# Second half of a setup on GpSimd, a causal mask in PSUM, one more convolution on TensorE, and a new order of decoding, in a three-chunk state-space, delta-rule and feed-forward kernel

**Profile.** How to read it: one execution, slowest core, us unless ns; L and a number is a source line. 1 busy time by engine, 2 the same in 40 slices (tenths; PEclk the granted TensorE clock), 3 DMA queues, 4 the chain that set the end, 5 groups by cost and what they waited for, 6 DMA issues and landing times.

```text
span 338.8 us, 9016 instructions; the slowest of 8 cores (335.4 to 338.8 us)
## 1 busy us (share of the span) xinstructions
PE 214.7 (63%) x3748; PEld 175.1 (52%) x3748; DVE 226.1 (67%) x599; ACT 116.5 (34%) x279; POOL 17.2 (5%) x26
## 2 busy tenths in 40 slices
PE   0000111999240696527468999999899986679990
PEld 0000110998230595423267996665898753278770
DVE  4889999889899969999978856536795214200000
ACT  3853021684832303127374132048713003030000
POOL 0000001000001100040200000041000001000000
PEclk9999999999755587555979999999999999859998
DMA  7895000000000200100110003001000000100001
GB/s 134 185 272 155 0 2 1 0 2 0 2 5 1 70 2 22 33 2 0 48 48 0 3 27 106 17 2 32 5 0 2 4 4 2 31 0 2 0 2 31
DMA packets 7400, 10.62 MB, mean 31 GB/s; under 512 B 2240, under 2 KB 4160, under 8 KB 7360
## 3 DMA queue, kind: packets, MB, share of 16 engines
q1 hardware_dynamic: 7360, 10.05, 11.6%
HBM read 9.26 MB, written 0.79 MB: 30 GB/s over the span
## 4 chain that ended last, share of the span: by engine, by line
PE 51%; DVE 18%; issue 14%; ACT 5%; POOL 1%; DVEq 0%; POOLq 0%; ACTq 0%
PE ps L1745 33%; PE ps L1927 9%; DVE scr L1115 3%; DVE tab L1117 3%; PE ps L1895 3%; DVE wgu L1167 1%; DVE scr L1114 1%; DVE tab L1114 1%; DVE cv L1184 1%; PE ps L1885 1%; PE ps L1851 1%; ACT xm L1679 1%; PE ps L1740 1%; PE ps L1860 1%; PE ps L1869 1%
## 5 line engine op out<-in xcount | busy, mean ns | idle before, releaser
L1745 PE MATMUL ps<-x2T_sg,wgu 128*128 128x128 f32 x528 | 67.6, 285 | 2.6 <-ACT xT L1538 1.5
L1745 PEld LDWEIGHTS ps<-x2T_sg,wgu 128*128 128x128 f32 x528 | 64.4, 199 | 8.1 <-issue 6.5
L1760 PE MATMUL ps<-tab 128*32 128x32 f32 x384 | 6.5, 235 | 55.3 <-DVE tab L1117 54.1
L1760 PEld LDWEIGHTS ps<-tab 128*32 128x32 f32 x384 | 5.6, 147 | 56.3 <-DVE tab L1117 54.9
L1927 PE MATMUL ps<-wdn,hid 128*128 128x512 f32 x66 | 32.9, 607 | 0.0
L1745 PE MATMUL ps<-xT,wqkv 128*128 128x128 f32 x192 | 29.1, 313 | 0.7 <-ACT xT L1538 0.7
L1377 DVE TENSOR_TENSOR hid<-x2T_sg,ps 128x256 f32<-128x256 f32 (+1 forms) x18 | 7.1, 394 | 33.6 <-ACT x2T_sg L1694 33.6
L1745 PEld LDWEIGHTS ps<-xT,wqkv 128*128 128x128 f32 x192 | 27.7, 226 | 3.2 <-issue 1.9
L1694 ACT ACTIVATE x2T_sg<-ps 128x256 f32<-128x256 f32 (+1 forms) x18 | 6.6, 366 | 51.6 <-PE ps L1745 51.6
L1425 ACT ACT_TABLE_LOAD x18 | 23.1, 1283 | 1.0 <-PEq L1939 0.7
L1658 ACT ACTIVATE arena<-ps 128x128 f32<-128x128 f32 x12 | 3.3, 278 | 49.4 <-PE ps L1860 49.3
(11 more groups left out here) (285 smaller groups left out, 430.9 us busy)
## 6 DMA issues: line engine op xcount, KB each, us to landing
wqkv<-in_wqkv SPq DMA_DIRECT2D x1, 2048.0 KB, 10.8
code<-in_dnp SPq DMA_DIRECT2D x5, 256.0 KB, 3.0
code<-in_gup SPq DMA_DIRECT2D x6, 192.0 KB, 3.6
wg<-in_wg SPq DMA_DIRECT2D x1, 1024.0 KB, 17.0
wo<-in_wo SPq DMA_DIRECT2D x1, 1024.0 KB, 8.3
out<-htok SPq DMA_DIRECT2D x24, 32.0 KB, 1.7
x2T_sg<-in_gus SPq DMA_DIRECT2D x24, 24.0 KB, 3.1
drdi<-in_dns SPq DMA_DIRECT2D x3, 128.0 KB, 3.8
```

Of the source, the lines that this page charges most:

```text
L1745: i = pe.matmul(dst, left(k), right(k), start=(k == 0), stop=(k == n - 1))
L1760: i = pe.matmul(out_[:, col:col + NB], left, right, start=True, stop=True)
```

**Timings so far.**

- time, median of 3: 340.26 us (340.16 to 342.05)
- the profiled execution: 340.58 us, span of its slowest core 338.8 us, the others 335.4 to 338.4
- TensorE busy: 214.7 us (63%), 3748 products
- VectorE busy: 226.1 us (67%), 599 instructions
- ScalarE busy: 116.5 us (34%), 279 instructions
- GpSimd busy: 17.2 us (5%), 26 instructions

**Computes.**

```python
def tok(log_dt, B, inv_A_real, A_imag, C, L=512):       # x is C: (16, 192, 64, 2)
    dtA = (-exp(inv_A_real) + 1j * A_imag) * exp(log_dt)[:, None]
    C = B * C * (exp(dtA) - 1.0) / A
    return 2.0 * einsum('chn,hnl->chl', C, exp(dtA[:, :, None] * arange(L))).real

def attn(x):                                            # (16, 192, 512)
    q, k, v = silu(causal_dwconv4(x @ w.T))             # q, k: 16 heads of 16, v: of 32
    beta = 2 * sigmoid(x @ b_w.T + bias); g = -exp(A_log) * softplus(x @ a_w.T + dt_bias)
    # per time step: S = S*exp(g); d = (v - k S)*beta; S = S + k d^T; o = q S
    return (rms(o) * silu(x @ g_w.T)) @ o_w.T

def ffn(x):                                             # weights: 4-bit codes, a scale per 128 inputs
    gate, up = split(x @ dequant(gate_up).T)            # 2 x 1408
    y = (silu(gate) * up) @ dequant(down).T
    return y / rms(y)

h = tok(...); h = h + attn(layernorm(h)); h = h + ffn(layernorm(h))
```

**Modification.** Five things are done at once.

1. The setup of r = 1 (`steps`, `phases`, `radii`, `fractions`, `drives`) is written for GpSimd, 97 instructions, where each fused VectorE operation on two tensors and a constant becomes two; its one reciprocal stays on VectorE (`inverse`).
2. The causal mask of the decay table is added in PSUM: four TensorE products add -1000 where the mask is off, ahead of the exponential, instead of a VectorE product afterwards.
3. The Gram blocks are multiplied by the decays in one VectorE product each, and ScalarE writes the copies masked by head parity (`split`), four per chunk, which VectorE did before.
4. `kg`, `tri`, `kd` and `vt` no longer lie in the table's buffer for chunk 1; each has one buffer for all chunks.
5. Chunk 1's convolution is done by TensorE with the diagonal matrices that chunk 0 uses (`convolve(1, m)`, 32 products), into banks 5 and 4; VectorE convolves chunk 2 alone. The decoding goes in the order of PLAN: gate-up pieces 0 and 1, then the down weights, then gate-up pieces 2 and 3. They wait until chunk 1's convolution has read the diagonals. All engines' lists are put in a new order; in VectorE's, `angles(1)` and `angles(2)` stand ahead of `rows_(0)` and `gates(0, 0)`, and unpacks 0 to 7 ahead of `hidden(0, 0)` (before, 0 to 3).

The diff, cut to its core:

```diff
+PLAN = [0, 1, EVEN, ODD] + list(range(ODD + 1, ODD + 1 + KF - DOWN_TILES)) + [2, 3]
+REST_AT = len(PLAN) - 2
+TILES = [KC if o < UP_PIECES else DOWN_TILES // 2 if o in (EVEN, ODD) else 1 for o in PLAN]
+CODE_LOADS = [10 if o < UP_PIECES else 9 if o in (EVEN, ODD) else 2 for o in PLAN]
...
-        own = [take(NBLK, 32) for _ in range(4)]
-        lent = [tab[:, 0].rearrange("p t r e d -> p (t r e d)")[:, k * C:(k + 1) * C].rearrange("p (n x) -> p n x", x=32) for k in range(4)]
-        kg, tri, kd, vt = ([own[k], lent[k], own[k]] for k in range(4))
...
+        def pool_order(steps, phases, radii, fractions, drives, root, output, down):
+            steps()
+            phases()
+            radii()
+            fractions()
+            drives()
...
+            def inverse():
+
+                t1 = cc[1][:, 4, :]
+                dve.wait_ge(p_den, 1)
+                dve.reciprocal(t1, t1).then_inc(p_inv, 1)
...
             def relate(c, part):
 
-                e = scr[:, 0:C].rearrange("p (i h n) -> p h n i", h=2, n=NBLK)
                 kk = ps[:, 3, :].rearrange("p (n q i) -> p q n i", q=2, i=SUB)
                 if part == 0:
                     dve.wait_ge(g_dd, c + 1)
+                    dve.wait_ge(g_br, c + 1)
                     dve.wait_ge(k_ps, c + 1)
+                    dve.wait_ge(k_e, 2 * c)
+                    dve.tensor_tensor(dk, kk[:, 0], dd, ALU.mult).then_inc(k_dk, 1)
+                if part == 1:
+                    dve.wait_ge(k_e, 2 * (c + 1))
                     dve.wait_ge(k_inv, c)
-                    scratch("relate", c, 0)
-                    for h in range(2):
-                        dve.scalar_tensor_tensor(e[:, h], kk[:, 0], minus[:, h:h + 1], dd, ALU.mult, ALU.mult).then_inc(k_free, 1)
-                    dve.wait_ge(k_free, 4 * c + 2)
-                    step(dve.transpose(scr[:, C:2 * C], scr[:, 0:C]))
-                    halves = scr[:, C:2 * C].rearrange("p (i h j) -> p h i j", h=2, j=SUB)
+                    scratch("relate", c, 1)
+                    step(dve.transpose(scr[:, 0:C], fb_flat))
+                    halves = scr[:, 0:C].rearrange("p (i h j) -> p h i j", h=2, j=SUB)
                     dve.tensor_tensor(am[:, 0:256].rearrange("p (i j) -> p i j", j=SUB), halves[:, 0], halves[:, 1], ALU.add).then_inc(k_am, 1)
-                if part == 1:
-                    dve.wait_ge(r_o, NS * c)
-                    step(dve.tensor_tensor(dn, dd, causal.unsqueeze(1).to_broadcast([P, NBLK, SUB]), ALU.mult))
-                    for h in range(2):
-                        dve.scalar_tensor_tensor(pb[:, :, SUB * h:SUB * h + SUB], kk[:, 1], pair[:, h:h + 1], dn, ALU.mult, ALU.mult).then_inc(k_free, 1)
+                if part == 2:
+                    dve.wait_ge(g_x, c + 1)
+                    dve.wait_ge(k_pb, 2 * c)
+                    dve.tensor_tensor(dq, kk[:, 1], dd, ALU.mult).then_inc(k_free, 1)
 
...
+            def scaled(out_, a, by):
+                return pool.tensor_scalar(out_, a, by, None, ALU.mult)
+
+            def moved(out_, a, by):
+                return pool.tensor_scalar(out_, a, by, None, ALU.add)
+
+            ai, br, bi, ar, t1, t2, s_, c_, em, er, ei_, t3, fr, fi = (cc[1][:, i, :] for i in range(14))
+            dt = exps[1][:, 0:TC]
+
+            def steps():
+
+                pool.wait_ge(set_in[1], 16 * N_SET)
+                k, f, bits = expw[1][0], expw[1][1], expw[1][2].bitcast(I32)
+                step(pool.tensor_scalar(k, dt, 1.0 / math.log(2.0), 126.0, ALU.mult, ALU.min))
+                step(pool.tensor_scalar(k, k, -126.0, ROUND, ALU.max, ALU.add))
+                step(moved(k, k, -ROUND))
+                step(scaled(t1, k, -LN2_HIGH))
+                step(pool.tensor_tensor(f, t1, dt, ALU.add))
+                step(scaled(t1, k, -LN2_LOW))
+                step(pool.tensor_tensor(f, f, t1, ALU.add))
+                step(pool.tensor_scalar(bits, k, 127.0, 8388608.0, ALU.add, ALU.mult))
+                step(scaled(k, f, 1.0 / math.factorial(8)))
+                for q in range(7, 0, -1):
+                    step(moved(k, k, 1.0 / math.factorial(q)))
+                    step(pool.tensor_tensor(k, k, f, ALU.mult))
+                step(moved(k, k, 1.0))
+                step(pool.tensor_tensor(dt, k, bits.bitcast(F32), ALU.mult))
+
+            def phases():
+
+                theta, u = em, expw[1][1]
+                step(pool.tensor_tensor(theta, ai, dt, ALU.mult))
+                step(scaled(t1, theta, TWO_PI_INV))
...
+            def radii():
+
+                rho, one, rate = expw[1][0], expw[1][2], exps[1][:, TC:2 * TC]
+                pool.wait_ge(exp_out, 2)
+                pool.wait_ge(p_u, 1)
+                step(scaled(ar, rate, -1.0))
+                step(pool.tensor_tensor(rho, ar, dt, ALU.mult))
+                step(pool.tensor_scalar(t1, rho, -18.0, 1.0 / 32, ALU.max, ALU.mult))
+                step(scaled(em, t1, 1.0 / math.factorial(9)))
+                for q in range(8, 0, -1):
+                    step(moved(em, em, 1.0 / math.factorial(q)))
+                    step(pool.tensor_tensor(em, em, t1, ALU.mult))
+                for _ in range(5):
+                    step(moved(t2, em, 2.0))
+                    step(pool.tensor_tensor(em, em, t2, ALU.mult))
+                moved(one, em, 1.0).then_inc(p_one, 1)
...
+            def drives():
+
+                to_r, to_i = (cc[1][:, 2 * n:2 * n + 2, :].rearrange("p k t -> p (k t)").rearrange("p (t b) -> p t b", b=B) for n in range(2))
+                pool.wait_ge(x_in[1], 16)
+                fr2, fi2 = (a.unsqueeze(2).to_broadcast([P, TC, B]) for a in (fr, fi))
+                go(pool.tensor_tensor(to_r, xri[1][:, 0], fr2, ALU.mult))
+                go(pool.tensor_tensor(xt[1][:, 0], xri[1][:, 1], fi2, ALU.mult))
+                go(pool.tensor_tensor(to_i, xri[1][:, 0], fi2, ALU.mult))
+                step(pool.tensor_tensor(xt[1][:, 1], xri[1][:, 1], fr2, ALU.mult))
+                go(pool.tensor_tensor(to_r, to_r, xt[1][:, 0], ALU.subtract))
+                pool.tensor_tensor(to_i, to_i, xt[1][:, 1], ALU.add).then_inc(p_drive, 1)
...
             def keys(c):
                 tables(SILU)
                 convolved = cv[:, 0:4, :].rearrange("p m r -> p (m r)")
-                if c == 0:
-                    act.wait_ge(b_dq, 1)
-                    act.activation(convolved, ps[:, 2, :], ACT.Silu).then_inc(b_silu, 1)
-                    act.activation(cb[:, 0:4, :, 0:HIST], cb[:, 0:4, :, TC:TC + HIST], ACT.Copy).then_inc(b_h0q, 1)
+                act.wait_ge(g_kb, 2 * c)
+                if c < 2:
+                    act.wait_ge(b_dq, c + 1)
+                    act.activation(convolved, ps[:, (2, 5)[c], :], ACT.Silu).then_inc(b_silu, 1)
+                    act.activation(cb[:, 0:4, :, 0:HIST], cb[:, 0:4, :, TC:TC + HIST], ACT.Copy).then_inc(b_hq, 1)
                 else:
-                    act.wait_ge(b_cq, c)
+                    act.wait_ge(b_cq, 1)
...
+            def split(c, part):
+                if part == 0:
+                    act.wait_ge(k_dk, c + 1)
+                    act.wait_ge(k_t2, c)
+                    act.wait_ge(k_am, c)
+                    e = fb_flat.rearrange("p (i h n) -> p h n i", h=2, n=NBLK)
+                    for h in range(2):
+                        act.activation(e[:, h], dk, ACT.Copy, scale=minus[:, h:h + 1]).then_inc(k_e, 1)
+                if part == 1:
+                    act.wait_ge(k_free, c + 1)
+                    act.wait_ge(r_o, NS * c)
+                    for h in range(2):
+                        act.activation(pb[:, :, SUB * h:SUB * h + SUB], dq, ACT.Copy, scale=pair[:, h:h + 1]).then_inc(k_pb, 1)
 
             def turned(c):
...
+            def convolve(c, m):
+                half = m // 4
+                bank = ((2, 7), (5, 4))[c][half]
                 pe.wait_ge(b_dg, m + 1)
-                pe.wait_ge((b_cbq, b_cbv)[half], 1)
+                pe.wait_ge((b_cbq, b_cbv)[half], c + 1)
+                if c and m % 4 == 0:
+                    (emptied_5, emptied_4)[half]("convolve", c, m)
                 i = product(ps[:, bank, (m % 4) * P:(m % 4 + 1) * P], lambda q: diag[TAPS * m + q], lambda q: cb[:, m, :, q:q + TC], TAPS)
                 if m % 4 == 3:
...
+                    pe.wait_ge(const_in, 16 * N_CONST)
                     for g in range(HH):
-                        i = pe.matmul(ps[:, 1, g * P:(g + 1) * P], gm[:, 8 * g:8 * g + 8, :].rearrange("p h m -> p (h m)"), upto, start=True, stop=True)
+                        pe.matmul(ps[:, 1, g * P:(g + 1) * P], ident, beyond.unsqueeze(1).to_broadcast([P, 8, SUB]), start=True, stop=False)
+                        i = pe.matmul(ps[:, 1, g * P:(g + 1) * P], gm[:, 8 * g:8 * g + 8, :].rearrange("p h m -> p (h m)"), upto, start=False, stop=True)
                     i.then_inc(g_x, 1)
```

The part of VectorE's list around chunk 0's first rows, with lines of the old one removed:

```diff
             level(0, 2)
+            inverse()
             level(1, 0)
+            unpack(1)
```

(147 more changed lines are left out.)

686 lines of the change are left out of this document (336 added, 350 removed).

**Effect.** New time over old: 1.0125, so slower.

The changed kernel takes 345.32 us (median of 4, 343.31 to 346.07) against 340.37 us of the kernel before on the same chip (340.16 to 342.05): ratio 1.0125, 95% interval 1.0069 to 1.0181. It is slower by 1.25%, where 328 us was forecast. Its profiled execution took 343.31 us, span of the slowest core 341.5 us, the others 335.5 to 341.4.

What follows compares the result with a forecast made beforehand. VectorE was taken to bound the kernel to about 175 us, then TensorE. 27 us off VectorE, less 6.4 and 3 us of added decoding, left about 18; a third off for waits gave 328 us, range 318 to 341.

Steps and rivals of the forecast that it cites:

- VectorE is full to 175 us, so what leaves it is gained: Up to about 175 us VectorE is full, 19.05 of 20 us busy; gain is how much sooner TensorE's tail begins.
- 27 us off, 9 us of decoding added ahead of the first hidden product, 18 us net: VectorE before the tail: setup 16.7, convolution 6.8, masked products about 3.5 us off; unpacks 6.4, scalings 3 us added.
- A third of the gain becomes waits: Before the feed-forward: some of VectorE's 18 us saving turns into waits, so a third is taken off.
- GpSimd at 0.45 us an operation ends near 50 us, just in time: Setup on GpSimd: 97 mostly dependent operations end near 50 us, before copies VectorE awaits; chunk 0's transposes began at 57.49 us.
- The alternative that I gave for the slower side: GpSimd's 64-column operations take 0.8 us; chain ends at 83, engines some 25 us behind, about 348 us; slower by over 1%: 0.1.
- Chunk 1's convolution on TensorE mostly hides: Before the tail: 32 products, 9 to 14 us, fall where TensorE is idle over half the time, so mostly hide.
- The tail keeps its work: From 174.79 us on, the tail's work is unchanged: TensorE 137 us busy of 164.

**Why the prediction was wrong.**

The main cause of the measured outcome: the work that left VectorE came back to it as waiting. Up to the first product of the feed-forward's hidden layer VectorE did 14.6 us less and waited 16.2 us more, and that product starts at 180.5 us, where it had started at 180.8. The largest of these waits, 9.6 of 27.5 us in two pieces, is for the setup on GpSimd. There it is a chain of 97 operations that begins at 7.3 us (the first one waits for a DMA) and ends at 62.0 us, so that chunk 1's angles, the first stage of VectorE that reads its results, begin at 64.0 us; with the setup on VectorE they had begun at 65.5. VectorE had 10 us less to do until then (45.8 us busy of 64.3, before 55.9 of 64.7, core 6) and could not use them. With 40 of the 97 operations left out the chain ended 5.2 us sooner, VectorE waited 5.1 us less, the first hidden product began 6.1 us sooner and the kernel took 339.2 us, 6.1 less. That the end is slower and not level comes behind the first hidden product, where in the profiled execution TensorE stalled on four of the eight cores.

Point by point:

- *VectorE is full to 175 us, so what leaves it is gained.* This step failed. The busy share, 19.05 of 20 us, was read right, and the inference from it was wrong: a full engine's relief counts only if what is taken from it is not awaited from elsewhere. With the setup alone moved to GpSimd, in the kernel before, the kernel took 345.3 us, 1.3% more, not less. With chunk 0 let past GpSimd's last stage its transposes came 5.7 us sooner, nothing behind them did, and VectorE waited as long in all (28.5 us for 27.5). From the first write-back of chunk 0's delta rule to its output projection VectorE went from 29.9 us busy of 31.9 to 25.1 of 33.2, and with 5.4 us of work added there the projection came only 1 to 2 us later.
- *27 us off, 9 us of decoding added ahead of the first hidden product, 18 us net.* VectorE's work to that product fell by 14.6 us, with 8.4 us of decoding added: right within 3.5 us. Decoding ended 18 us sooner (the last scaling began at 199.8 us, before at 217.5), and TensorE had no use for it: behind the first hidden product none of its waits of over 0.35 us had been for decoding.
- *A third of the gain becomes waits.* The mis-sized term: all of it did. The waits grew by 16.2 us, where 6 had been allowed.
- *GpSimd at 0.45 us an operation ends near 50 us, just in time.* Missed: 48.9 us of operations, 0.50 us each, and 5.9 us of gaps, from 7.3 us on, to 62.0 us. The operations were forecast 5 us too short, and the gaps between dependent ones were left out. Nor was it asked when the result was due: the old chunk 1 table began at 65.5 us. The alternative that I gave for the slower side (0.8 us an operation, the chain ending at 83 us, all engines 25 us behind it, 348 us) had the right mechanism, a chain that is waited for, and came near the time by luck: the chain ended at 62 us and at the first hidden product nothing was behind.
- *Chunk 1's convolution on TensorE mostly hides.* Right. With three of its four taps left out chunk 0's output projection began at 154.8 us, with all at 154.5. (The kernel took 342.5 us so, 2.8 less, which the stages up to there don't show.)
- *The tail keeps its work.* Its work yes, its time not on every core. (TensorE's share of it was misread, 137 us busy of 164; the trace of the kernel before has 142.4. The sum did not use it.) From the first hidden product to VectorE's last operation the mean of the cores is 152.6 us (151.0 before). It is 150.4 us on four cores, and 154.7 on the four others, where TensorE stalled for about 2 us near 238 us and went on at a lower granted clock (0.51 to 0.82 from 240 to 246 us, 1.00 on the others): there the stretch from chunk 1's second transposes to chunk 2's first write-back took 27.1 to 28.3 us, 23.5 on the others and 24.1 on all cores before. TensorE's new order has more ahead of chunk 2's output projection, 11.5 us from the delta rule's last write-back on all cores, before 8.8 to 9.4; on the cores without the stall this is won back ahead of it. The metric is the slowest core, and it lay 2.5 to 5.4 us above the mean of the eight in the four executions; in the kernel before 0.9 to 3.6 us, in 17 executions on another chip.

The Trainium skill, "GPSIMD Engine Reference", section "Engine selection", puts two-input elementwise work on GpSimd at about twice VectorE's time. The trace lies on both sides of it: 0.31 us for a product of 64 columns with VectorE idle, 1.4 times the 0.225 us of a fused operation of VectorE, and 0.60 us on average beside a busy VectorE, 2.6 times.

Still open: how the 1.25% divides. The profiled execution was the fastest of four and shows about half of it, and there the cores without the stall lose nothing. But with chunk 2's small products moved no core stalled near 238 us, and the kernel still took 343.8 us, ratio 1.0088 (1.0056 to 1.0120), which overlaps the changed kernel's interval; the slowest core lay nearer to the mean (1.7 to 3.5 us above it), and the mean was no lower (339.5 us in both). Of the 16.2 us of added waiting only the 5.1 us that the shorter chain takes away are tied to a cause by a run. The mask in PSUM, the copies on ScalarE, the buffers and the order of decoding were not tried one by one. Nor was it tried to copy the early results of the chain (the angles' own input is ready after its second stage) ahead of the late ones.

**What to carry to other kernels.**

Before work is moved off a full engine, write down when its result is due and when the other engine can have it, with the start of its inputs, its own price for each unfused operation beside a busy VectorE, and every in-order list that the result passes through; here it was due at 65.5 us and ready at 62 to 64, so that freeing 16.7 us was worth 1.5. Ask for each removed term what will end the wait of the next operation once it is gone; a busy share of 95% doesn't answer that. And with eight cores and the slowest as metric, look at a stage on every core: the mean shows only half of a stall that four of them have.

**What the runs showed of the hardware.**

**GpSimd beside VectorE.** A GpSimd product of 64 columns takes 0.31 us when VectorE idles (90 of them in the changed kernel, none over 0.33) and 0.60 us on average, up to 1.30, when VectorE is busy throughout (108). Next to VectorE's products of 1024 columns one can take about as long as one of these, and of VectorE's one is a little longer too (1.33 for 1.22 us). Core 6, GpSimd and then VectorE:

```profile
47.01 0.32 POOL L1486 TENSOR_TENSOR wdn<-wdn 128x64 f32<-128x64 f32 x1
...
55.69 1.30 POOL L1503 TENSOR_TENSOR wdn<-wdn 128x64 f32<-128x64 f32 x1
56.95 1.30 POOL L1504 TENSOR_TENSOR wdn<-wdn 128x64 f32<-128x64 f32 x1
```

```profile
55.59 1.22 DVE L1136 TENSOR_TENSOR tab<-tab,coef 128x1024 f32<-128x1024 f32 x1
56.74 1.33 DVE L1137 TENSOR_TENSOR scr<-tab,coef 128x1024 f32<-128x1024 f32 x1
```

The Trainium skill, "SBUF — State Buffer", section "SBUF: two separate sides", says that the two share a pair of ports under an exclusive lock for the whole instruction, when VectorE's has two SBUF inputs; the trace agrees here, with one GpSimd operation of 1.30 us beside each of two long VectorE ones.

**TensorE's stall in a burst of small products.** On cores 1, 3, 5 and 6 of the changed kernel TensorE stops for 1.8 to 2.1 us within chunk 2's 128 products of 32x32, waiting for nothing that the trace shows. On just these four the transfer of a block of instructions begins 0.9 to 1.4 us after chunk 1's second transposes, in the burst; on cores 0, 2, 4 and 7 it begins 0.7 to 1.3 us ahead of them. The profiled executions of three variants with the same list on TensorE (the chain cut short, chunk 0 let past GpSimd's last stage, eight scalings twice) show the same: of the 32 cores 17 stall, for 1.5 to 2.3 us and each just ahead of the 97th of the 128 products, with the block begun 0.9 to 1.5 us after the transposes; on the 15 others it began 0.7 to 1.3 us ahead of them. From the first hidden product to VectorE's last operation the 17 take 154.1 us on average, the 15 150.8. Core 6, TensorE's timeline, then windows of core 6 and of core 7 (us, then PE, PEld, DVE, ACT, POOL busy, granted clock, DMA share, GB/s):

```profile
236.97 1.02 PE L1994 MATMUL ps<-arena 32*32 32x32 f32 x96
239.78 0.65 PE L1994 MATMUL ps<-arena 32*32 32x32 f32 x32 [1.78 <-issue]
```

```profile
238.00:240.00 2.00, 0.22 (x17) 0.22 (x20) 0.00 (x0) 1.11 (x4) 0.00 (x0) 0.78 0.00 0
240.00:246.00 6.00, 6.00 (x57) 5.94 (x50) 4.26 (x12) 2.54 (x3) 0.00 (x0) 0.51 0.01 3
```

```profile
238.00:240.00 2.00, 2.00 (x21) 2.00 (x20) 1.80 (x6) 1.49 (x4) 0.00 (x0) 1.00 0.03 8
240.00:246.00 6.00, 6.00 (x57) 6.00 (x55) 5.73 (x24) 2.88 (x6) 0.00 (x0) 1.00 0.00 0
```

After the stall core 6 runs six microseconds at a granted clock of 0.51, the lower of the two levels (1.2 GHz). Core 1 has the same stall, and from chunk 1's second transposes to chunk 2's first write-back it needs 27.4 us, core 6 28.3 and core 7 23.6. The stall of 2 us so costs 3.5 to 4.7 in that stretch. The Trainium skill, "Runtime: NRT & Kernel Launch", section "Instruction fetch mechanics", describes a fetch in blocks of 256 instructions that runs ahead and is mostly hidden; on four cores here it was not. That the late block is the cause is what the order of events on the 32 cores suggests; it was not tested apart from the move of the products, after which no core stalled there.
